# Second cross-attention of a perceiver kernel: another order of the row maximum, its spread, the outputs and the score tiles

### What does this kernel compute?

```python
def _L1_xattn_ref(x, latents, mask, ...):          # x: context (16, 1601, 96), latents (16, 64, 128), 2 heads of 64
    xn = layernorm(x, ln_x_g, ln_x_b)
    ln = layernorm(latents, ln_l_g, ln_l_b)
    q = ln @ Wq.T
    kv = jnp.concatenate([xn @ Wkv.T, ln @ Wlkv.T], axis=1)
    k, v = (kv[..., :INNER], kv[..., INNER:])
    qn = rmsnorm(q, qn_g) * SCALE                  # per head
    kn = rmsnorm(k, kn_g)
    attn = jnp.einsum('bhid,bhjd->bhij', qn, kn)
    attn = jnp.where(full_mask[:, None, None, :], attn, -jnp.finfo(attn.dtype).max)
    attn = jax.nn.softmax(attn, axis=-1)
    out = jnp.einsum('bhij,bhjd->bhid', attn, v)
    return out @ Wo.T + bo
# expert stage: gates are the top 3 (first layer, 31 experts) or top 2 (second, 8) of the router;
# every expert is computed on all 1024 rows: X += gates[:, e] * (act(x @ w1[e] + b1[e]) @ w2[e])
```

### Which lines change?

- The loop over batches on TensorE is written out in three parts. Batch 0 takes its maximum before and between the keys of batch 2. In batches 1 to 13 the spread stands after nine of 13 output tiles, and the first four score tiles of the next batch stand before the values. Batches 14 and 15 issue all outputs before the maximum is turned, with warming matmuls between, and the spread right after the values.
- VectorE: the row maximum stands between the two square sums of batch j+2 (batch 0: before both).
- The norm at the end has two parts (tiles 0 to 6, and 7) in place of three; its statistics of tiles 0 to 6 are taken after the last subtraction.
- The expert stages' first release stands at the start of VectorE's program.

```diff
--- before.py
+++ after.py
@@ -1901,9 +1901,8 @@
                     scale_context(j)
                     if j + 1 < BATCHES:
                         key_recips(j + 1)
-                lead.root(pool, 0)
                 project.set_values(pool)
-                for part in (1, 2):
+                for part in range(2):
                     lead.root(pool, part)
 
 
@@ -1918,8 +1917,8 @@
                                            cext[0:DC + 1, j % BUFS, tile(k)], WAk[:], start=True, stop=True)
                 ins.then_inc(k_made, 1)
 
-            def scores(pe, j):
-                for k in range(KT):
+            def scores(pe, j, tiles):
+                for k in tiles:
                     if k in (0, 8) and j > 0:
                         pe.wait_ge(scaled, 3 * (j - 1) + 1 + k // 8)
                     if k == FULL and j > 0:
@@ -1929,8 +1928,9 @@
                     if k == 7:
                         ins.then_inc(scores_ready.sem, 1)
 
-                nc.tensor.matmul(ps[:, 3, P:2 * P], m.xT[:, batch(j // 2)], Ulat[:, batch(j)], start=True, stop=True
-                                 ).then_inc(scores_ready.sem, 1)
+                    if k == FULL:
+                        nc.tensor.matmul(ps[:, 3, P:2 * P], m.xT[:, batch(j // 2)], Ulat[:, batch(j)], start=True,
+                                         stop=True).then_inc(scores_ready.sem, 1)
 
             def output(pe, j, tiles):
                 for k in tiles:
@@ -2032,42 +2032,60 @@
                     keys(pe, 1, p)
                 pe.wait_ge(u_copied, 2)
                 pe.wait_ge(vlat_ready, 2)
-                for j in range(BATCHES + 1):
-                    if j < BATCHES:
-                        scores(pe, j)
-                    if j == 0:
-                        for c in range(1, 4):
-                            queries_through_keys(pe, c)
-                        pe.wait_ge(u_copied, 8)
+                EARLY = 4
+                scores(pe, 0, range(0, KT))
+                for c in range(1, 4):
+                    queries_through_keys(pe, c)
+                pe.wait_ge(u_copied, 8)
+                turn_max(pe, 0)
+                keys(pe, 2, 0)
+                keys(pe, 2, 1)
+                spread_max(pe, 0)
+                keys(pe, 2, 2)
+                keys(pe, 2, 3)
+                scores(pe, 1, range(0, EARLY))
+                for j in range(1, BATCHES - 2):
+                    scores(pe, j, range(EARLY, KT))
                     if j >= 3 and j % 2 == 1:
                         turn_attn(pe, (j - 3) // 2)
-                    if j + 2 < BATCHES:
-                        keys(pe, j + 2, 0)
+                    keys(pe, j + 2, 0)
                     if j >= 3 and j % 2 == 1:
                         project_attn(pe, (j - 3) // 2)
-                    if j + 2 < BATCHES:
-                        for p in range(1, 4):
-                            keys(pe, j + 2, p)
-                    if j == BATCHES:
+                    for p in range(1, 4):
+                        keys(pe, j + 2, p)
+                    output(pe, j - 1, range(0, 2))
+                    turn_max(pe, j)
+                    output(pe, j - 1, range(2, 9))
+                    spread_max(pe, j)
+                    output(pe, j - 1, range(9, KT))
+                    scores(pe, j + 1, range(0, EARLY))
+                    values(pe, j - 1)
+                for j in range(BATCHES - 2, BATCHES):
+                    scores(pe, j, range(EARLY, KT))
+                    if j == BATCHES - 2:
                         pe.wait_ge(k_squared, 4 * BATCHES)
-                        keep_busy(nc, m, 4, 9)
-                    if j > 0:
-                        output(pe, j - 1, range(0, 2))
-                    if j < BATCHES:
-                        turn_max(pe, j)
-                    if j > 0:
-                        output(pe, j - 1, range(2, KT))
-                    if j < BATCHES:
-                        spread_max(pe, j)
-                    if j == BATCHES:
-                        lead.turn(pe, 0, 4)
-                        lead.turn(pe, 1, 5)
-                    if j > 0:
-                        values(pe, j - 1)
+                    if j % 2 == 1:
+                        turn_attn(pe, (j - 3) // 2)
+                        keep_busy(nc, m, 4, 2)
+                        project_attn(pe, (j - 3) // 2)
+                    output(pe, j - 1, range(0, KT))
+                    keep_busy(nc, m, 4, 3)
+                    turn_max(pe, j)
+                    values(pe, j - 1)
+                    keep_busy(nc, m, 4, 2)
+                    spread_max(pe, j)
+                    if j + 1 < BATCHES:
+                        scores(pe, j + 1, range(0, EARLY))
+                    else:
+                        keep_busy(nc, m, 4, 6)
+                output(pe, BATCHES - 1, range(0, KT))
+                lead.turn(pe, 0, 4)
+                values(pe, BATCHES - 1)
                 pe.wait_ge(scaled, 3 * BATCHES)
                 lead.copied.wait(pe, 1)
                 project.product(pe, 0, 0, 0)
                 turn_attn(pe, PAIRS - 1)
+                lead.turn(pe, 1, 5)
                 project.product(pe, 1, 0, 1)
                 project_attn(pe, PAIRS - 1)
                 project.values(pe, 0, 2)
@@ -2172,12 +2190,12 @@
                         copy_output(act, j - 1)
                     if j == BATCHES:
                         lead.copy(act, 0, 4)
-                        lead.copy(act, 1, 5)
                     if j < BATCHES:
                         for half in range(2):
                             exp(act, j, half)
                     if j > 0:
                         divide(act, j - 1)
+                lead.copy(act, 1, 5)
                 copy_attn(act, PAIRS - 1)
                 lead.copy(act, 2, 4)
                 lead.copied.wait(act, 3)
@@ -2307,28 +2325,30 @@
                         update_x(dve, (j - 3) // 2)
                     if j < BATCHES:
                         take_max(dve, j)
-                    if j + 2 < BATCHES:
-                        for half in range(2):
-                            sum_squares(dve, j + 2, half)
-                        clamp_squares(dve, j + 2)
-                    if j < BATCHES:
+                    if j == 0:
                         whole_max(dve, j)
                         less_max(dve, j)
+                    if j + 2 < BATCHES:
+                        sum_squares(dve, j + 2, 0)
+                    if 0 < j < BATCHES:
+                        whole_max(dve, j)
+                    if j + 2 < BATCHES:
+                        sum_squares(dve, j + 2, 1)
+                        clamp_squares(dve, j + 2)
+                    if 0 < j < BATCHES:
+                        less_max(dve, j)
                     if j == BATCHES:
-                        lead.rows(dve, 1, 6, 7)
+                        lead.rows(dve, 0, 0, 4)
                     if j > 0:
                         recip_sums(dve, j - 1)
-                    if j == BATCHES - 2:
-                        dve.wait_ge(x_updated, PAIRS - 2)
+                    if j == BATCHES - 1:
+                        dve.wait_ge(x_updated, PAIRS - 1)
                         lead.part(dve, 0)
-                    if j == BATCHES - 1:
-                        lead.rows(dve, 0, 0, 6)
-                        dve.wait_ge(x_updated, PAIRS - 1)
-                        lead.part(dve, 1)
+                lead.rows(dve, 0, 4, 7)
                 update_x(dve, PAIRS - 1)
                 dve.wait_ge(x_updated, PAIRS)
-                lead.part(dve, 2)
-                lead.rows(dve, 2, 7, 8)
+                lead.part(dve, 1)
+                lead.rows(dve, 1, 7, 8)
                 norm_steps.close(chain.n)
     for tally, n in ((var_ready, 1), (rstd_ready, 1), (rows_normed, PAIRS), (rows_turned, 2), (xT_ready, 2)):
         tally.close(n)
@@ -2525,6 +2545,7 @@
                 def add_extra():
                     if left:
                         chain.link(V.tensor_tensor(m.X[:], m.X[:], left.pop(0)[:], ALU.add))
+                dve.sem_inc(gated.sem, 2 + PAIRS)
                 xh_ready.wait(dve, 1)
                 V.tensor_tensor(xl[:], m.xT[:], xh[:], ALU.subtract).then_inc(xl_ready.sem, 1)
                 chain.mark(V.memset(a[:, :, E:E + SPARE], -1.0))
@@ -2562,7 +2583,6 @@
                 while left:
                     add_extra()
 
-                dve.sem_inc(gated.sem, 2 + PAIRS)
                 for e in range(n_experts):
                     bank = 4 + 2 * (e % unroll % 2)
                     gated.wait(dve, 2 + PAIRS + PAIRS * e)
@@ -2727,7 +2747,7 @@
         c0, s0 = scope()
         led = ExitStack()
         m.V = led.enter_context(nc.sbuf_tensor("V1", [P, PAIRS, HP, 34], F32))
-        lead = LeadNorm(nc, m, m.scoped(led, "lead1"), ((0, 6), (6, 7), (7, 8)), 1e-5)
+        lead = LeadNorm(nc, m, m.scoped(led, "lead1"), ((0, 7), (7, 8)), 1e-5)
```

### What did one profiled run look like?

The page is one execution under the profiler, slowest core; times in us unless marked ns, Lnnn a source line. Parts: engine busy times, 40 slices in busy tenths (PEclk is TensorE's granted clock), DMA queues, the critical chain, the costliest instruction groups (busy, mean ns, idle before and its releaser), DMA issues. The chain is left out here.

```text
span 1157.6 us, 20662 instructions
## 1 busy us (share of the span) xinstructions
PE 1076.2 (93%) x7099; PEld 849.5 (73%) x7120; DVE 786.3 (68%) x1910; ACT 567.7 (49%) x988; POOL 600.1 (52%) x507
## 2 busy tenths in 40 slices
PE   6999999999999989799977999789999978999998
PEld 4667777777777757556655899668898965769897
DVE  5466787777867878499945799768888865841112
ACT  2577767777677635344442333354343413543431
POOL 5466776677767556257760144476565533521110
PEclk9999999999999999999987999899999979999999
DMA  6244231113112000222101233343354301001110
GB/s 139 43 124 107 59 68 42 42 42 85 42 42 44 1 0 1 52 53 66 44 2 43 61 85 85 86 114 87 90 128 99 96 1 57 1 1 38 38 36 18
DMA packets 115857, 65.56 MB, mean 57 GB/s; under 512 B 91356, under 2 KB 110920, under 8 KB 115784
## 3 DMA queue, kind: packets, MB, share of 16 engines
q1 hardware_dynamic: 115784, 64.62, 23.5%
HBM read 63.86 MB, written 0.52 MB: 56 GB/s over the span
## 5 line engine op out<-in xcount | busy, mean ns | idle before, releaser
L565 POOL TENSOR_TENSOR l_probs_low<-l_probs,l_probs_high 128x512 fp32r<-128x512 f32 x96 | 128.4, 1338 | 128.0 <-ACT l_probs L520 128.0
L519 ACT ACTIVATE l_probs_high<-ps 128x512 fp32r<-128x512 f32 (+1 forms) x208 | 124.8, 600 | 83.9 <-PE ps L400 82.6
L2571 DVE SCALAR_TENSOR_TENSOR X<-ps,gates,X 128x128 f32<-128x128 f32 x328 | 88.5, 342 | 112.7 <-PE ps L2442 112.5
L638 DVE TENSOR_REDUCE l_mx<-ps 128x1 fp32r<-128x1602 f32 x64 | 116.8, 1825 | 64.2 <-PE ps L377 64.2
L2499 ACT ACTIVATE e_hid<-ps,e_b 128x1024 f32<-128x1024 f32 x68 | 75.9, 1117 | 117.5 <-PE ps L2432 117.5
L2442 PEld LDWEIGHTS ps<-e_w,e_hid 128*128 128x128 f32 x1088 | 127.1, 194 | 7.5 <-issue 3.8
L2442 PE MATMUL ps<-e_w,e_hid 128*128 128x128 f32 x1088 | 128.8, 278 | 3.4 <-DVEq L2565 3.4
L666 DVE TENSOR_TENSOR l_probs_low<-l_probs,l_probs_high 128x512 fp32r<-128x512 f32 (+1 forms) x112 | 119.0, 1067 | 16.1 <-ACT l_probs L520 15.8
L520 ACT ACTIVATE l_probs<-ps 128x512 f32<-128x512 f32 (+1 forms) x208 | 123.9, 595 | 0.0
L1882 POOL TENSOR_TENSOR l_krec<-l_n,nhalf 128x26 f32<-128x26 f32 x16 | 71.6, 4477 | 65.5 <-DVE l_n L2198 65.4
L398 PE MATMUL ps<-l_u_high,l_ctxT_high 97*128 97x512 f32 (+1 forms) x208 | 89.1, 428 | 1.8 <-ACT l_probs L520 0.8
(11 more groups left out here) (376 smaller groups left out, 2439.3 us busy)
## 6 DMA issues: line engine op xcount, KB each, us to landing
l_ctxT<-in_ctxT SPq DMA_DIRECT2D x32, 600.4 KB, 4.8
ctx_nat<-in_ctx SPq DMA_DIRECT2D x16, 576.0 KB
l_ctx<-in_ctx SPq DMA_DIRECT2D x16, 576.0 KB
wide_context<-in_ctx SPq DMA_DIRECT2D x9, 576.0 KB
e_w<-in_w SPq DMA_DIRECT2D x18, 256.0 KB, 3.1
e_w<-in_w SPq DMA_DIRECT2D x64, 64.0 KB, 2.0
e_context<-in_ctx SPq DMA_DIRECT2D x7, 576.0 KB
X<-in_x SPq DMA_DIRECT2D x1, 512.0 KB, 3.7
```

What stands on the lines that cost most here:

```text
L519: nc.scalar.activation(ph[0:r, s, :], score, ACT.Exp).then_inc(probs_high, 1)
L565: return nc.gpsimd.tensor_tensor(out, x, high, ALU.subtract)
L638: nc.vector.tensor_reduce(mx[:, b, r:r + 1], ps[:, MAXB:MAXB + 4, :].rearrange("p c n -> p (c n)")[:, 0:CTX + 1], axis=AX.X, op=ALU.max).t ...
L2571: V.scalar_tensor_tensor(out=m.X[:, tile, :], in0=ps[:, bank + tile // 4, (tile % 4) * P:(tile % 4 + 1) * P], scalar=m.gates[:, tile, e:e ...
```

### How fast was the old version?

| what | value |
| --- | --- |
| time, median of 3 runs | 1158.5 us (1156.67 to 1159.36) |
| time of the profiled execution, and its span | 1159.41 us, 1157.6 us |
| busy PE (TensorE matmul), DVE (VectorE), ACT (ScalarE), POOL (GpSimd) | 1076.2, 786.3, 567.7, 600.1 us |
| steady batches of the second cross-attention, 800 to 927 us: busy PE, DVE, POOL; granted TensorE clock | 119.76, 105.83, 73.88 us; 1.00 |
| its last two batches, 927 to 957 us: busy PE, DVE, POOL; granted clock | 22.64, 17.56, 10.33 us; 0.77 |
| spread of the maximum (L1965), first and last of 16 batches | 779.4 and 956.5 us |

### What happened to the run time?

Change in run time: -1.3%.

The changed kernel takes 1144.8 us (1142.18 to 1146.29), beside 1158.93 us for the kernel before on the same chip: 0.9869 of it, 95% interval 0.9854 to 0.9884, or 14.1 us less. The forecast was 1143 us. The profiled execution took 1144.43 us over a span of 1142.6 us.

A forecast was written before the change was run, and what follows sets the result against it. In three places another engine was taken to set the pace: first expert stage, cross-attention's ends, steady batches. Gains of 5 + 6.5 + 4 us, steady batches 0, sum to 15.5 us, so 1143 us; range 1137 to 1150 us.

The forecast's parts named there:

- First expert stage: TensorE's 3.43 us wait before its first down product goes, with part of the low-clock time after it: 5 us.
- End of the cross-attention: Batches 14 and 15: spread right after the row maximum saves 9.5 us, about 3 us given back: 6.5 us.
- 9.5 us of waits: VectorE's subtraction waits 4.90 us in batch 14 and 4.59 in batch 15 for a spread behind 22 output products.
- 3 us given back: Statistics of seven row tiles now follow the last subtraction, and the last products stand behind them: about 3 us.
- Start: Start of the cross-attention: batch 1's 2.38 us wait and some late square sums ahead of batch 0's maximum go: 4 us.
- wait of 2.38 us: VectorE's subtraction of the maximum in batch 1 waits this long for a spread behind 22 output products; it goes.
- late square sums: Square sums standing ahead of batch 0's maximum; some of them go, within the 4 us counted at the start.
- Steady batches: Twelve batches: VectorE subtracts sooner but waits for the same scores; GpSimd's work moves about 0.2 us later: 0 gain.
- sum of 15.5 us: Whole kernel: 5 us at the expert stage, 6.5 at the end and 4 at the start, so 1143 us.

### Why the prediction came out: three gains of the right kind, steady batches a little worse than counted

The main cause of the 14.1 us is not the steady loop over the batches of the cross-attention, in which much of the diff lies, but three places where an engine stood waiting: the first expert stage (5.9 us), the start of the cross-attention (3.9 us) and its end (5.8 us net). The steady batches took 0.9 us more. For each place an edit was tried alone on the chip. These four terms add up to 14.7 us; the profiled spans differ by 15.0 us and the medians by 14.1 us.

- **First expert stage: forecast 5 us.** The step was that the 3.43 us wait of the first down product goes, with part of the slow-clock time behind it. Right. The early release alone made the kernel before 7.2 us faster (1152.08 for 1159.3 us; the interval allows 4.1 to 8.6 us), and the stretch from the router to the cross-attention took 117.2 for 123.1 us, so the term is 5.9 us. TensorE had been idle 3.43 us, and its next 16 products took 3.75 us at a granted clock of 0.50; without the wait for VectorE they take 2.02 us at 1.00. No gain was forecast in the second expert stage, since no wait was seen there. It took 125.1 for 126.4 us in the two traces, but kernels with the same code there took 125.0 to 126.6 us.
- **End of the cross-attention: forecast 6.5 us, as 9.5 us of waits less 3 us given back by the norm.** From the maximum of batch 14 to the subtraction of batch 15 it took 12.7 for 20.5 us, 7.8 us less; from there to the second router 76.3 for 74.3 us, 2.0 us more. Net 5.8 us. Two sizes were off by 1 to 2 us and nearly cancelled. The 9.5 us counted the two waits as gone, but each subtraction still waits 0.9 us (0.89 and 0.88 us) for its maximum to be turned, reduced and spread. And the 3 us given back were too many: kernels with the new code in that stretch took 74.9 to 76.3 us, the two with the old 74.2 and 74.3 us. Putting the turned maximum and its spread back into their old places in the last two batches cost 4.05 us (1148.85 us), and the subtraction again waited 4.82 and 2.40 us; the stretch was 4.7 us longer. So at least 4.7 of the 7.8 us are this order's. The other 3.1 us were there with the old places too, beside warming matmuls, early score tiles and later statistics, which were not told apart; 1.4 us also came in the kernel before with only the early release, whose code there was unchanged. Taking out the matmuls that only warm TensorE, in the new order, left the stretch at 12.6 us and the kernel at 1145.38 us, 0.6 us more, although the granted clock there fell from 1.00 to 0.93. In the old order the clock does count, as it sets how long the 22 output products ahead of the spread take: 4.90 us at 0.50, 2.56 us at 1.00. Warming alone in the old order was not tried.
- **Start: forecast 4 us, from the wait of 2.38 us in batch 1 and the late square sums.** The first three periods took 35.7 for 39.6 us, and the old order in batch 0 alone cost 3.8 us (1148.62 us). The size was right, but the larger part is a wait the forecast named only in passing: VectorE had idled 4.20 us for the squares of batch 2 while the maximum of batch 0 was ready to be turned, and the period from batch 0 to 1 fell from 15.5 to 12.8 us. The wait of 2.38 us was not a fixed price of the old order: in the kernel before with only the early release the 22 products ahead of that spread took 2.57 for 4.23 us, and the wait was 0.72 us. That the total came so near to 4 us is in part luck.
- **Steady batches: forecast 0.** The step was that VectorE subtracts sooner but then waits for the same scores, and that the row maximum, put ahead of the clamp of the next square sums, delays GpSimd by about 0.2 us, which eats what the early score tiles save. The eleven periods from batch 3 to 14 took 125.3 for 124.4 us, so this term was off by 0.9 us. The two mechanisms were there. Before, the maxima came 11.19 and 11.46 us apart by turns; now every one comes 11.39 us after the last, which is the 11.19 us of the batches that GpSimd had held up, plus 0.2 us. But the 0.2 us alone does not decide: with the row maximum back behind the clamp those periods were 11.19 us again, the others grew to 11.61 us, and two batches took what they take now (22.80 for 22.78 us).

The sum of 15.5 us is 1.4 us above the 14.1 us measured. The steady batches, the end and the expert stage were off by 0.9, 0.7 and 0.9 us, in both directions, and single runs of the changed kernel lie between 1142.18 and 1146.29 us, so the 1.4 us can't be laid on one term.

What happened in the loop shows where the expected gain went. VectorE no longer waits 0.84 us in each batch for the spread, and it starts to scale the next scores 0.46 us sooner after the maximum is turned (5.32 for 5.78 us, from 917.43 to 922.75 us and from 880.31 to 886.09 us). The lines, before and after:

```profile
877.79 1.09 DVE L2220 TENSOR_TENSOR l_tops<-l_s 128x896 f32<-128x896 f32 x1
...
880.31 0.33 PE L1960 MATMUL ps<-ident,l_mx 128*128 128x128 f32 x1
...
883.37 2.09 DVE L2237 TENSOR_TENSOR l_s<-l_s,ps 128x1024 f32<-128x1024 f32 x2 [0.84 <-PE ps L1965]
...
886.09 2.07 DVE L2210 TENSOR_TENSOR l_s<-ps,l_krec 128x1024 f32<-128x1024 f32 x2 [0.56 <-PE ps L1927]
```

```profile
917.43 0.33 PE L1960 MATMUL ps<-ident,l_mx 128*128 128x128 f32 x1 [0.53 <-DVE l_mx L2244]
...
919.62 2.09 DVE L2255 TENSOR_TENSOR l_s<-l_s,ps 128x1024 f32<-128x1024 f32 x2
...
921.56 2.17 PE L1926 MATMUL ps<-l_u,l_ctxT 98*128 98x128 f32 x18
...
922.75 2.07 DVE L2228 TENSOR_TENSOR l_s<-ps,l_krec 128x1024 f32<-128x1024 f32 x2 [0.82 <-ACT l_probs L2117]
```

The last line puts its wait down to ScalarE's exponentials, but the code waits there for those of an earlier batch, long done; what it needs is the eighth score tile, the fourth of the nine that TensorE makes from 921.56 us. So VectorE does wait for scores, as forecast.

But the first step of its pairwise maximum then meets GpSimd's context scaling, and grew from 1.69 + 1.08 to 2.34 + 1.55 us in two batches, 1.12 us in all, against 2 x 0.46 = 0.92 us saved; the period of two batches grew by 0.13 us (22.78 for 22.65 us). With GpSimd scaling 6 of 13 context tiles, and the other seven left unscaled, the kernel took 1133.57 us, 11.2 us less, and the period of two batches fell by 1.59 us, just what that step gave back (2.30 for 3.89 us). With the row maximum back behind the clamp, that step took 1.46 + 1.08 us, yet the spread then waited 0.42 us, the period stayed (22.80 us), and the kernel took 1142.34 us, not told apart from the changed one. So of the order in the steady loop nothing is left as gain.

The Trainium skill, page SBUF — State Buffer, section on the two separate sides, names the mechanism: a VectorE instruction with two SBUF inputs and a GpSimd instruction that reads SBUF take the shared port pair by an exclusive lock, the later one "fully blocks". The traces agree: the maximum's first step, with two SBUF inputs, takes 1.08 us alone, and ends 0.94 to 0.95 us after the scaling's end wherever the scaling held it up. The subtraction of the maximum, which has one input in PSUM, took 2.08 to 2.09 us before and after, also beside GpSimd's power.

What stays open is which single edit in the loop saved the 0.46 us: the early score tiles were not tried alone.

### What carries over to other kernels?

Look for the places where an engine stands while a ready value waits behind queued work, above all at the ends of a loop, before the steady period is touched: here three such places gave all the gain. Before an order is changed to start an engine's work sooner, ask what it will then run beside: here the earlier start fell into another engine's lock and was worth nothing. A step whose duration varies by turns for the same shape (1.08 and 1.69 us) marked such a collision here, and with it the chain that sets the period.

### What did the runs show of the hardware?

- The first step of the pairwise maximum, 1.08 us alone, took 1.21 to 2.58 us when it started during GpSimd's context scaling and was held up by it. Its end stood fixed to the scaling's end: 927.38 for 926.43 us, 857.57 for 856.63 us, and with half the scaling 852.85 for 851.90 us.
- GpSimd's power, which took 4.47 us on 26 columns, did not hold the subtraction up (2.09 us beside it).
- Sixteen down products took 3.75 us behind an idle time of 3.43 us (granted clock 0.50), and 2.02 us behind one of 1.34 us (1.00). Twenty-two output products took 4.90 us behind an idle time of 3.78 us (0.50) and 2.56 us behind one of 1.00 us (1.00). The granted clock in the last two batches was 0.77 before, 1.00 after.
